# Rotated halves on ScalarE, routing logits in column groups, and a row scale written in place

**Profile.** How to read it: one execution, slowest core, us unless ns; L and a number is a source line. 1 busy time by engine, 2 the same in 40 slices (tenths; PEclk the granted TensorE clock), 3 DMA queues, 4 the chain that set the end, 5 groups by cost and what they waited for, 6 DMA issues and landing times. The chain is left out here.

```text
span 1208.9 us, 23595 instructions
## 1 busy us (share of the span) xinstructions
PE 980.1 (81%) x8771; PEld 799.1 (66%) x8803; DVE 865.8 (72%) x2122; ACT 518.3 (43%) x938; POOL 479.8 (40%) x396
## 2 busy tenths in 40 slices
PE   5999999998898799989898883921499999999910
PEld 4666666776676677767677762920388888888810
DVE  5688888888987788988888864567557656555326
ACT  3333433434575455555555552210144444445314
POOL 1212222222344445555555542100536676665234
PEclk9999999999998899999999995555699999999965
DMA  8100000000000000000000003700334354453255
GB/s 274 37 1 0 0 0 0 0 1 1 1 0 0 1 2 2 2 1 0 0 0 0 0 2 105 236 4 0 124 79 106 69 118 111 110 108 54 26 118 191
DMA packets 51725, 56.97 MB, mean 47 GB/s; under 512 B 11347, under 2 KB 43604, under 8 KB 51668
## 3 DMA queue, kind: packets, MB, share of 16 engines
q1 hardware_dynamic: 37794, 37.97, 9.6%
q0 software_dynamic: 12288, 17.05, 8.4%
q10 hardware_dynamic: 1586, 1.19, 0.3%
HBM read 35.09 MB, written 21.10 MB: 46 GB/s over the span
## 5 line engine op out<-in xcount | busy, mean ns | idle before, releaser
L148 POOL TENSOR_TENSOR ln_rstd<-ln_var,ln_mhalf 128x4 f32<-128x4 f32 x72 | 78.1, 1086 | 304.4 <-DVE ln_var L142 304.4
L1720 POOL DMA_INDIRECT acc_dram<-moe_o,moe_mine x64 | 107.4, 1679 | 111.6 <-ACT moe_o L1766 94.5
L1972 DVE TENSOR_TENSOR moe_h<-bank,moe_gate 128x512 f32<-128x512 f32 x64 | 44.2, 691 | 99.5 <-PE bank L87 99.5
L1100 POOL TENSOR_TENSOR hh_feat<-hh_ex,hh_rtot 128x1024 f32<-128x1024 f32 x32 | 62.0, 1936 | 120.4 <-DVE hh_rtot L1319 120.4
L1711 POOL DMA_INDIRECT moe_got<-z_dram,moe_mine x64 | 71.2, 1112 | 96.8 <-DVE moe_mine L1937 77.6
L85 PE MATMUL bank<-moe_rh,moe_wl 128*128 128x512 f32 x256 | 101.9, 398 | 1.5 <-issue 1.5
L86 PE MATMUL bank<-moe_rl,moe_wh 128*128 128x512 f32 x256 | 100.3, 392 | 0.0
L87 PE MATMUL bank<-moe_rh,moe_wh 128*128 128x512 f32 x256 | 100.2, 392 | 0.0
L1776 ACT ACTIVATE moe_gate<-bank 128x512 f32<-128x512 f32 x64 | 38.3, 598 | 84.5 <-PE bank L87 84.5
L85 PE MATMUL bank<-moe_wh,moe_hl 128*128 128x256 f32 x256 | 72.9, 285 | 0.0
L87 PE MATMUL bank<-moe_wh,moe_hh 128*128 128x256 f32 x256 | 72.4, 283 | 0.0
(11 more groups left out here) (286 smaller groups left out, 3049.0 us busy)
## 6 DMA issues: line engine op xcount, KB each, us to landing
moe_raw<-in_w SPq DMA_DIRECT2D x24, 512.0 KB, 5.1
x<-in_x SPq DMA_DIRECT2D x8, 512.0 KB, 12.0
z_dram<-moe_o SPq DMA_DIRECT2D x8, 512.0 KB, 3.8
acc_dram<-moe_zeros SPq DMA_DIRECT2D x8, 512.0 KB, 4.6
cl_y<-acc_dram SPq DMA_DIRECT2D x8, 512.0 KB, 4.4
out<-cl_y SPq DMA_DIRECT2D x8, 512.0 KB, 3.0
moe_got<-z_dram,moe_mine POOLq DMA_INDIRECT x64, 2.8
acc_dram<-moe_o,moe_mine POOLq DMA_INDIRECT x64, 3.8
```

The source lines that it names most:

```text
L148: pool.tensor_tensor(self.rstd[:, :], self.var[:, :], self.mhalf[:, :], ALU.pow).then_inc(rstd_ready, 1)
L1100: pool.tensor_tensor(feat[:, par, :].rearrange("p (h e) -> p h e", e=HD), ex[:, :, :, :].rearrange("p h s e -> p (h s) e"), rtot[:, :, :]. ...
L1720: pool.indirect_dma_start(s.acc_dram, rows_of(e, j), o[:, j, :], None, compute_op=ALU.add)\
L1972: nc.vector.tensor_tensor(h[:, q % 2, :], bank[4 + q % 2][:, :], gate[:, q % 2, :], ALU.mult)\
```

**Timings so far.**

| what | value |
|---|---|
| median of the runs | 1209.4 us |
| the profiled execution's own time | 1210.68 us |
| its span | 1208.9 us |
| busy in the span: PE, DVE, ACT, POOL | 81%, 72%, 43%, 40% |
| gated attention, 65 to 85 us: PE, DVE, ACT busy of 20.0 us | 18.19, 15.38, 7.97 us, clock 1.00 |
| third layer, 500 to 521 us: PE, DVE, ACT, POOL busy of 21.0 us | 16.55, 18.20, 8.93, 10.16 us, clock 0.94 |
| routing, 745 to 794 us: PE, DVE, ACT, POOL busy of 49.0 us | 41.19, 26.50, 11.74, 7.94 us, clock 0.50, 205 GB/s |

**Computes.**

```python
# layer 1: gated attention, width of a head 64
qk = silu(x @ Wqk.T + bqk)
heads = qk[..., None, :] * gamma + beta          # four heads
def _rope(x):
    x1, x2 = x[..., :half], x[..., half:]
    return concatenate([x1*cos - x2*sin, x2*cos + x1*sin], axis=-1)
# layer 3: linear attention with softmax features, 16 heads of 16
q = concatenate([softmax(q @ Wq_map + b), softmax(-(q @ Wq_map) - b)])
# layer 4: experts choose their tokens
scores = softmax(xt @ wg, axis=-1)               # xt: 4096 x 256, wg: 256 x 8
top_scores, sel = top_k(scores.T, 1024)
```

**Patch.**

1. Gated attention: the two products with `turn` are gone. ScalarE writes the turned halves into the same two PSUM banks, in eight activations of 32 partitions per sequence, from the silu's result with gamma and beta in turned order and with the sign in them. The first four stand before the silu of v's tiles 0 and 1, the others before that of tiles 2 and 3.
2. Third layer: GpSimd writes `rs` itself and DVE's copy is gone; the statistics that it rests on are finished one tile earlier.
3. Routing: `wg` is stationary (padded to 32 columns) and z moves in rows of 512; the four products of a pair of sequences write four groups of 32 partitions of a bank. ScalarE copies that bank, and four products with a constant matrix `pairs` turn the result and add its halves. The normalising moves from DVE to ScalarE, and the statistics of the first two sequences move ahead of the meeting point, into the end of the third layer on DVE, before `low_yT(NG - 1)`.

```diff
@@ gated attention, ScalarE
+        def turned(j):
+            for n in range(4):
+                to, from_ = slice(n * HALF, (n + 1) * HALF), slice((n ^ 1) * HALF, ((n ^ 1) + 1) * HALF)
+                nc.scalar.activation(bank[3 + j][to, :], sT[from_, :], ACT.Identity, bias=turn_bias[to, j:j + 1],
+                                     scale=turn_scale[to, j:j + 1]).then_inc(turn_done, 1)
...
             nc.scalar.activation(sT[:, :], bank[2][:, :], ACT.Silu, bias=bqk[:, :]).then_inc(s_ready, 1)
+            act.wait_ge(s_ready, b + 1)
+            if first:
+                act.wait_ge(turn_ready, 2)
             for t in range(TT):
+                if t % 2 == 0:
+                    turned(1 - t // 2)
                 act.wait_ge(v_biased, TT * b + t + 1)
@@ gated attention, VectorE
-                dve.wait_ge(turn_done, 2 * b + i + 1)
+                dve.wait_ge(turn_done, 8 * b + 4 * i + 4)
                 steps.did(nc.vector.tensor_tensor(lsin[:, j, :], bank[3 + j][:, :], sin[:, :], ALU.mult))
@@ gated attention, TensorE
-            for i, j in enumerate((1, 0)):
-                pe.wait_ge(lin_ready, 2 * b + i + 1)
-                pe.wait_ge(o_ready, EC * b)
-                nc.tensor.matmul(bank[3 + j][:, :], turn[:, :], lin[:, j, :], start=True, stop=True).then_inc(turn_done, 1)
@@ third layer, GpSimd
+    def row_root(pool, var_ready, at):
+        pool.wait_ge(var_ready, at)
+        pool.tensor_tensor(rs[:, :], nm.var[:, :], nm.mhalf[:, :], ALU.pow).then_inc(rs_ready, 1)
...
                 if t == 1 and not last:
-                    pool.wait_ge(fvar_ready, b + 1)
-                    pool.wait_ge(rs_ready, b + 1)
-                    nm.root(pool, frstd_ready)
+                    pool.wait_ge(p_ready, TT * b + TT)
+                    pool.wait_ge(v_ready, TT * b + TT)
+                    row_root(pool, fvar_ready, b + 1)
...
+        for n, norm in enumerate(s.moe_norms):
+            pool.wait_ge(next_var, n + 1)
+            norm.root_shift(pool, next_rstd, n + 1, next_shift)
         root_shift(B - 1)
@@ third layer, VectorE
-    def hold_rstd():
-        nc.vector.tensor_copy(rs[:, :], nm.rstd[:, :]).then_inc(rs_ready, 1)
...
                     if t == 2:
-                        dve.wait_ge(v_ready, g + 2)
-                        dve.wait_ge(frstd_ready, b + 1)
-                        hold_rstd()
                         dve.wait_ge(rs_ready, b + 2)
...
-                if t == 0 and not last:
-                    nm.whole_stats(nc, steps, fvar_ready)
...
                     front_tile(b + 2, t)
+                    if t == TT - 1:
+                        nm.whole_stats(nc, steps, fvar_ready)
...
         divide(NG - 1)
+        for n, norm in enumerate(s.moe_norms):
+            norm.stats(nc, steps, [tile_of(x, n, t) for t in range(TT)], next_var, minus=True)
         low_yT(NG - 1)
@@ routing, TensorE
+            def across(i):
+                pe.wait_ge(g_in, 32)
+                pe.wait_ge(zT_ready, 2 * KC * (i + 1))
+                if i >= 2:
+                    pe.wait_ge(both_ready, i - 1)
+                for par in range(2):
+                    for k in range(KC):
+                        q = KC * par + k
+                        last = nc.tensor.matmul(b_across[i % 2][q * W32:(q + 1) * W32, :], wg[:, k, :], zbuf_t(par, k),
+                                                start=True, stop=True)
+                last.then_inc(across_done, 1)
-            def logit(b, par):
-                pe.wait_ge(zT_ready, KC * b + KC)
+            def logit(i):
+                pe.wait_ge(both_ready, i + 1)
...
                 for t in range(TT):
-                    for k in range(KC):
-                        last = nc.tensor.matmul(bank[2][:, bass.ds((TT * b + t) * NE, NE)], zbuf_t(par, k)[:, t * P:(t + 1) * P],
-                                                wg[:, k, :], start=k == 0, stop=k == KC - 1)
+                    last = nc.tensor.matmul(rows[:, :, t, :], both[:, t * P:(t + 1) * P],
+                                            pairs[:, :].rearrange("p (r e) -> p r e", r=2), start=True, stop=True)
@@ routing, ScalarE
+            norm(0)
+            norm(1)
+            for i in range(B // 2):
+                move_zT(2 * i)
+                if 2 * i + 2 < B:
+                    norm(2 * i + 2)
+                move_zT(2 * i + 1)
+                if 2 * i + 3 < B:
+                    norm(2 * i + 3)
+                move_both(i)
```

More of the change, by code:

```diff
@@ L200, in gau_layer @@
     cos, sin = sb("cos", [P, T]), sb("sin", [P, T])
-    turn = sb("turn", [P, P])
+    turn_scale, turn_bias = sb("turn_scale", [P, 2]), sb("turn_bias", [P, 2])
+    turn_sign = sb("turn_sign", [P, 1])
     ln1 = sb("ln1", [P, 2, KC])
@@ L236, in gau_layer @@
     v_done, v_biased, v_ready = sem("v_done"), sem("v_biased"), sem("v_ready")
+    turn_ready = sem("turn_ready")
     turn_done, lcos_ready, rope_ready = sem("turn_done"), sem("lcos_ready"), sem("rope_ready")
@@ L244, in gau_layer @@
     b_out = [bank[3], bank[4], bank[2], bank[7]]
+    HALF = QK // 2
     p = GauProgram()
@@ L251, in sync @@
         sp.dma_start(wg.full[:, :, :], w["WgT"].rearrange("(k p) n -> p k n", p=P)).then_inc(w_late[1], 16)
-        sp.dma_start(turn[:, :], w["turn"]).then_inc(w_small, 16)
+        sp.dma_start(turn_scale[:, :], w["gamma_turnT"]).then_inc(w_small, 16)
+        sp.dma_start(turn_bias[:, :], w["beta_turnT"]).then_inc(w_small, 16)
+        sp.dma_start(turn_sign[:, :], w["turn_sign"]).then_inc(w_small, 16)
         sp.dma_start(bg[:, :], w["bgT"]).then_inc(w_small, 16)
@@ L265, in sync @@
         s.hedgehog_loads.issue(sp, w)
-    W_EARLY, W_VEC, W_SMALL, W_ROWS = 16 * 2, 16 * 5, 16 * 2, 16 * 6
+    W_EARLY, W_VEC, W_SMALL, W_ROWS = 16 * 2, 16 * 5, 16 * 4, 16 * 6
     def gpsimd(pool):
@@ L336, in move_xn, with body @@
                                          scale=ln1[:, 0, k:k + 1]).then_inc(xn_high, 1)
-        def body(b, last=False):
+        def turned(j):
[3 more added lines that the diff above has]
+                                     scale=turn_scale[to, j:j + 1]).then_inc(turn_done, 1)
+        def body(b, first=False, last=False):
             act.wait_ge(qk_done, b + 1)
             nc.scalar.activation(sT[:, :], bank[2][:, :], ACT.Silu, bias=bqk[:, :]).then_inc(s_ready, 1)
+            act.wait_ge(s_ready, b + 1)
+            if first:
+                act.wait_ge(turn_ready, 2)
             for t in range(TT):
+                if t % 2 == 0:
+                    turned(1 - t // 2)
                 act.wait_ge(v_biased, TT * b + t + 1)
@@ L376, in scalar @@
         act.wait_ge(w_small, W_SMALL)
-        with act.Fori(0, B - 1) as b:
+        body(0, first=True)
+        with act.Fori(1, B - 1) as b:
             body(b)
@@ L515, in vector @@
             low_w(n + 1, m)
+        dve.wait_ge(w_small, W_SMALL)
+        for table in (turn_scale, turn_bias):
+            nc.vector.tensor_scalar(table[:, :], table[:, :], turn_sign[:, :], None, ALU.mult).then_inc(turn_ready, 1)
         dve.wait_ge(w_vec, W_VEC)
@@ L719, in gpsimd @@
         s.hh.fill_pool(pool)
-        s.norm.ahead_root(pool, s, 2)
+        s.hh.row_root(pool, s.ahead_var, 2)
         body(B - 2, last=True)
@@ L1057, in hedgehog_layer @@
     fill, row_step, rows_ready, comp_done = sem("fill"), sem("row_step"), sem("rows_ready"), sem("comp_done")
-    fvar_ready, frstd_ready, rs_ready = sem("fvar_ready"), sem("frstd_ready"), sem("rs_ready")
+    fvar_ready, rs_ready = sem("fvar_ready"), sem("rs_ready")
     rvar_ready, rrstd_ready, shift_ready = sem("rvar_ready"), sem("rrstd_ready"), sem("shift_ready")
     z_ready = sem("z_ready")
+    next_var, next_rstd, next_shift = sem("next_var"), sem("next_rstd"), sem("next_shift")
     xT_done, xT_high, xT_low = sem("xT_done"), sem("xT_high"), sem("xT_low")
@@ L1275, in open_vector @@
     def open_vector(dve):
-        dve.wait_ge(s.ahead_rstd, s.aheads)
-        hold_rstd()
         low_xT(dve, 0, b_xT)
@@ L1552, in hedgehog_layer @@
     pr = out_program
+    pr.row_root = row_root
     pr.open_pool, pr.fill_pool, pr.gpsimd = open_pool, fill_pool, gpsimd
@@ L1568, in moe @@
 def moe(nc, s, w):
-    x, norms, bank, ident = s.x, (s.norm, s.norm2), s.bank, s.ident
+    x, norms, bank, ident = s.x, s.moe_norms, s.bank, s.ident
     GE = G_TILES * NE
@@ L1592, in moe @@
         o = sb("o", [P, BLK, D])
-        wg = sb("wg", [P, KC, NE])
+        wg = sb("wg", [P, KC, W32])
+        pairs = sb("pairs", [P, 2 * NE])
+        both = sb("both", [P, T])
         ones, below = sb("ones", [P, P], BF16), sb("below", [P, P], BF16)
@@ L1628, in moe @@
         g_in = sem("g_in")
-        var_ready, rstd_ready, z_ready = sem("var_ready"), sem("rstd_ready"), sem("z_ready")
-        zT_done, zT_ready, logits_done = sem("zT_done"), sem("zT_ready"), sem("logits_done")
+        var_ready, rstd_ready, shift_ready, z_ready = sem("var_ready"), sem("rstd_ready"), sem("shift_ready"), sem("z_ready")
```

(77 more changed lines are left out.)

**After the run.** Run time went down by 2.4%.

The changed kernel takes 1179.5 us (median of 4 runs, 1177.72 to 1184.05) against 1209.5 us for the kernel before in the same runs (1209.14 to 1211.2). The ratio is 0.9755, 95% interval 0.9725 to 0.9785: 30 us less, where the prediction had 15 us less.

What follows compares the result with a forecast made beforehand. DVE was taken to pace the third layer, TensorE at half clock routing, with TensorE off gated attention's path. Third layer 12.5 + gated attention 1 + routing 1.5 = 15 us less, so 1194.5 us; range 1187 to 1203.

Steps and rivals of the forecast that it cites:

- a copy that stands still beside a GpSimd multiply: Third layer: DVE's copy of `rs` takes 1.84 us in the median, 0.16 us at its shortest; seven of eight copies.
- the term of the sum for this layer: Third layer: removing seven copies and their hand-over saves 7 x 1.8 = 12.5 us.
- all of it in the first sequence: Gated attention: only the first sequence gains, 1 us in all.
- TensorE is off the path there: Gated attention: TensorE loses 1.7 us per sequence, but DVE works almost without a gap, so TensorE is off the path.
- the sign: Gated attention: the change was forecast as a gain, 1 us.
- the size of the eight pieces: Gated attention: ScalarE needs 8 x 0.6 us more per sequence.
- the eighth: Gated attention: ScalarE's fourth and eighth piece should come just before DVE asks.
- The statistics delay the last tile's low part: End of third layer: the moved statistics, 2.5 us each, delay its last tile by 4 us.
- The third sequence waits for the store of z: Routing: the third batch waits for a store landing at 755.8 us, whatever starts earlier, so only three pairs gain.
- The products in column groups run together: Routing: narrow products side by side in column groups run together; a pair needs about 1.7 + 1.7 us instead of 6.8.
- a pair: Routing: ScalarE, with 7.2 us per pair, and the order of hand-overs set about 7.7 us against 10.
- the term for the three remaining pairs: Routing: only three pairs of sequences gain, 5.5 us, before the 4 us delay from the moved statistics.

**Why the prediction was wrong.**

The measured outcome, 30 us less, has one main cause, and the prediction held half of it. In the third layer (linear attention) DVE set the pace, and two of its tiny instructions stood still until a long GpSimd instruction beside them was over: a copy of 128x4 elements, 1.84 us in place of 0.16 us, seven times, and an addition of 128x4 elements in the next sequence's statistics, 2.35 us in place of 0.16 us, five times. The change removed the copy and moved the statistics to a tile in which GpSimd is idle. With these two edits alone the kernel took 1181.8 us, 27.3 us less. Below, the layer's stretch is the time from the first to the last start of its 32 projections; it fell from 298.1 us to 270.3 us.

- The third layer, predicted 12.5 us less from the copy alone. The mechanism, a copy that stands still beside a GpSimd multiply, was right and its size about right: with only the copy gone the stretch lost 15.0 us and the kernel 11.5 us. The failed step is the term of the sum for this layer, 12.5 us, which measured 27.8 us in the stretch: the sum had no term for the statistics that the change finishes one tile earlier, so it put them at nothing without a reason. With only these statistics moved the kernel took 1197.8 us, 11.3 us less. The row that gives shortest, median and longest of their addition `ln_cv` in the kernel before (151, 157 and 2356 ns) would have shown it.
- Why the copy stood still the prediction left open. Written as a reduction, in the same place with the same waits, it took 0.14 us and the kernel 1194.5 us, 14.6 us less: the form of the instruction decides, not the hand-over. The Trainium skill, page "SBUF — State Buffer", section "Who interferes with whom", says that tensor_reduce never contends for the ports that DVE and GpSimd share on trn2. With that rule this run agrees.
- Gated attention, predicted 1 us less, all of it in the first sequence. That TensorE is off the path there held: its two products per sequence, put at 1.7 us, went and no period became shorter. The first sequence gained nothing either (second silu of gated attention at 52.36 us, 52.41 us before), and the sign was wrong: with the turn back on TensorE and all else as changed the kernel took 1176.3 us against 1179.6 us. The failed step is the size of the eight pieces in which ScalarE writes the turned halves, put at 0.6 us each. They took (shortest/median/longest ns)

```profile
L347 ACT ACTIVATE bank<-gau_sT,gau_turn_bias,gau_turn_scale x64: 772/775/779, 19.1 to 268.7; 32x512 f32<-32x512 f32 x64
```

so the eighth ended later than DVE asked for it; the fourth, at 160.65 us, was in time, as forecast. In the kernel after (silu, the two groups of four pieces, the sine multiplies, the additions):

```profile
156.75 0.69 ACT L352 ACTIVATE gau_sT<-bank,gau_bqk 128x512 f32<-128x512 f32 x1 [4.75 <-PE bank L87]
...
157.48 3.17 ACT L347 ACTIVATE bank<-gau_sT,gau_turn_bias,gau_turn_scale 32x512 f32<-32x512 f32 x4
...
161.86 3.18 ACT L347 ACTIVATE bank<-gau_sT,gau_turn_bias,gau_turn_scale 32x512 f32<-32x512 f32 x4
...
164.35 1.41 DVE L465 TENSOR_TENSOR gau_lsin<-bank,gau_sin 128x512 f32<-128x512 f32 x2
...
165.88 1.29 DVE L469 TENSOR_TENSOR gau_rope<-gau_lcos,gau_lsin 128x512 f32<-128x512 f32 x2
```

The eighth piece ends at 165.04 us. The second sine multiply needs it, so the first addition starts 1.53 us behind the first sine multiply. In the kernel before, with the first sine multiply at 163.59 us, it was 1.31 us:

```profile
164.90 1.29 DVE L451 TENSOR_TENSOR gau_rope<-gau_lcos,gau_lsin 128x512 f32<-128x512 f32 x2
```

These 0.22 us, in a chain in which DVE has hardly a gap, are most of the 0.27 us by which a period grew; every steady sequence of the two traces shows them. A piece writes a quarter of the partitions and still takes 0.78 us, more than the 0.69 us of the silu, which writes all of them. The other path at risk, the delayed silu of v, cost nothing that shows: in the fourth period, compared instruction by instruction, no other gap of DVE changed by more than 0.03 us.

- Routing, predicted 1.5 us net (5.5 us gained in three pairs of sequences, 4 us lost to the moved statistics), measured 5.9 us between the traces and 5.5 us between two kernels that differ in routing and its moved statistics alone. Timeline of the kernel after: the last tile of the third layer with the moved statistics ahead of it, and routing from its start to the finished logits.

```profile
700.51 0.42 DVE L1349 TENSOR_TENSOR hh_y<-bank,hh_rden 128x256 f32<-128x256 f32 x1
700.85 1.39 DVE L126 BATCH_NORM_STATS2 ln_stats<-x 128x6 f32<-128x256 f32 x4
...
705.51 0.42 DVE L1321 TENSOR_TENSOR hh_yT_low<-bank,hh_yT_high 128x256 fp32r<-128x256 f32 x1
...
716.91 1.28 ACT L1768 ACT_TABLE_LOAD   x1 [3.78 <-PEq L988]
...
732.24 2.08 ACT L158 ACTIVATE moe_o<-x,ln_shift,ln_rstd 128x256 f32<-128x256 f32 x4 [9.03 <-issue]
...
734.37 1.97 PE L2053 MATMUL bank<-ident,moe_o 128*128 128x128 f32 x8 [10.09 <-ACT moe_o L158]
...
736.27 1.08 PE L2066 MATMUL bank<-moe_got,moe_wg 128*32 128x512 f32 x4
...
737.12 1.08 PE L2066 MATMUL bank<-moe_got,moe_wg 128*32 128x512 f32 x4
...
749.13 1.97 PE L2053 MATMUL bank<-ident,moe_o 128*128 128x128 f32 x8 [1.82 <-ACT moe_o L158]
...
755.27 1.06 PE L2066 MATMUL bank<-moe_got,moe_wg 128*32 128x512 f32 x8 [0.91 <-issue]
...
757.04 0.97 PEld L2075 LDWEIGHTS bank<-moe_pairs,moe_both 128*128 128x128 f32 x8 [1.62 <-ACT moe_both L1790]
...
758.15 0.42 DVE L1873 TENSOR_REDUCE moe_top<-bank 128x32 f32<-128x256 f32 x1 [17.00 <-PE bank L2075]
```

The same points of routing in the kernel before: the transposes of the third and of the seventh sequence, and the first reduction of the finished logits.

```profile
757.21 1.97 PE L2013 MATMUL bank<-ident,moe_o 128*128 128x128 f32 x8 [1.95 <-DVE moe_o L171]
...
777.28 1.95 PE L2013 MATMUL bank<-ident,moe_o 128*128 128x128 f32 x8
...
790.90 0.42 DVE L1833 TENSOR_REDUCE moe_top<-bank 128x32 f32<-128x256 f32 x1 [13.88 <-PE bank L2021]
```

Most of its steps held. The statistics delay the last tile's low part: it comes 5.0 us behind the last division, and came 1.4 us behind it before. From that division to the start of routing it is 16.4 us against 12.1 us, 4.3 us more, forecast 4. The third sequence waits for the store of z, until 15.3 us after the stage's start (716.9 us), 16.2 us before. The products in column groups run together: 8 passes of 512 columns take 1.94 us at half clock and 1.06 us at full clock. And a pair, forecast at 7.7 us in place of 10, took 7.4 us (734.37 to 749.13 us is two pairs).

The step that failed is the term for the three remaining pairs, 5.5 us, which measured 9.2 us: from the third sequence's normalising to the finished logits it is 25.9 us against 35.1 us. The term had no working of its own; three pairs at the prediction's 2.3 us would have been 6.9 us. Of the 9.2 us, 5.3 us fell into the first two of these pairs, 4.6 us into the last pair with the end of the chain (9.0 us from its first transposes to the logits, 13.6 us before), and 0.7 us were lost at the start. At the end no other work follows that the logits could hide behind: their last 6.83 us on TensorE became 2.9 us of products, copy and products again. By the prediction's own 1.7 + 1.7 us and a copy of 0.6 us, 4.0 us was to be expected there at half clock (an estimate); the 1.1 us between that and the 2.9 us measured go, by this estimate, with the clock, which the prediction had at half while it rose. Granted clock in short stretches of the kernel after (the column before DMA share and GB/s):

```profile
717.00:732.00 15.00, 3.94 (x16) 3.14 (x16) 8.96 (x44) 6.20 (x11) 2.74 (x6) 0.61 0.63 191
732.00:738.00 6.00, 3.63 (x16) 1.77 (x16) 2.12 (x10) 5.00 (x10) 1.82 (x3) 0.50 0.99 334
738.00:742.00 4.00, 2.26 (x21) 2.03 (x18) 2.46 (x13) 3.73 (x8) 0.68 (x3) 0.93 0.93 306
742.00:746.00 4.00, 4.00 (x21) 2.20 (x22) 0.00 (x0) 3.16 (x7) 2.20 (x4) 0.61 0.80 267
746.00:750.00 4.00, 2.17 (x17) 2.08 (x16) 0.00 (x0) 4.00 (x10) 0.14 (x1) 0.82 0.78 263
750.00:754.00 4.00, 4.00 (x29) 2.44 (x27) 0.00 (x0) 3.39 (x8) 0.00 (x0) 0.75 0.96 324
754.00:758.00 4.00, 2.38 (x20) 1.41 (x19) 0.00 (x0) 1.77 (x4) 0.00 (x0) 1.00 0.61 200
```

Before, all of routing stood at 0.50. Here it is 0.50 from 732 to 738 us, 0.61 to 0.93 in the stretches behind the first wide products (736.27 us), and 1.00 in the last stretch. With the third layer's two edits alone it stayed at 0.50, and in three traces with routing changed it was 0.65 to 0.70, so the rise goes with the edits of this stage. Which of them raised it is not shown: no run separated the wide products from the others, and in this trace the clock stood above 0.50 once already between 717 and 732 us, behind sixteen transposes and ahead of any wide product.

The 30 us are therefore 27.3 us from the third layer and 5.5 us from routing, less 3.3 us for gated attention (about 2 us of it steady, the rest scatter), which gives 29.5 us. Not settled is the scatter: the changed kernel ran between 1177.7 and 1184.1 us, and traces of one kernel differ by single delays of about 1.5 us.

**What to carry to other kernels.**

Look for the longest case of every small instruction on the pacing engine, not for its mean: an instruction that takes 0.16 us in most places and 2.35 us in five hides in any sum of busy time. When a DVE instruction ends together with a GpSimd instruction that started just before it, move it to where GpSimd is idle, let GpSimd write the result itself, or write it in a form that isn't held, such as a reduction over one element. When a change only moves instructions, cost the place they leave and the place they go to. The changed kernel still has such cases: in the second layer the squaring `ln_sq` of the same statistics, 0.16 us elsewhere, took 0.89 and 0.94 us and ended with a GpSimd multiply beside it.

**What the runs showed of the hardware.**

- An SBUF copy and an SBUF addition of 128x4 elements on DVE waited for the whole of a GpSimd instruction of 1.9 and 2.4 us beside them, while a reduction of 4 elements (0.14 us), one of 1024 elements (1.21 us), BATCH_NORM_STATS2 (0.41 to 0.43 us, started behind the residual addition in five places of the changed kernel) and an instruction with one operand in PSUM (0.74 us) did not.
- An activation of 32 partitions and 512 elements from SBUF to PSUM, with scale and bias per partition, took 0.78 us; the silu of 128 partitions from PSUM, with bias alone, took 0.69 us.
- In routing TensorE's granted clock stayed at its lower level, 1.2 GHz, through all of it in the kernel before, also while TensorE worked without a gap on products of 8 moving columns and transposes (765 to 785 us). With routing changed its mean was 0.65 to 0.70 in three traces, and 8 passes of 512 columns in column groups took 1.94 us at the lower level and 1.06 us at the upper.
